# Edge gather of a graph network's third layer: six chunks in eight groups fetched by one-hot matmuls, attribute products two chunks at a time

**Profiler page.** One profiled execution on the slowest core, in us unless ns is written; L12 is line 12 of the kernel. 1 busy time (PEld: TensorE's weight loads), 2 busy tenths in 40 slices (PEclk: granted clock), 3 DMA queues, 4 the chain that ended last, 5 costly groups with the idle time before them and its releaser, 6 DMA issues. The chain is left out here.

```text
span 5198.9 us, 131296 instructions
## 1 busy us (share of the span) xinstructions
PE 4676.6 (90%) x34377; PEld 3270.3 (63%) x34377; DVE 3423.3 (66%) x11586; ACT 2029.1 (39%) x4573; POOL 2901.2 (56%) x2940
## 2 busy tenths in 40 slices
PE   4999999999999999798978888888889888699878
PEld 2666666666666665598865555555555555499778
DVE  6788888888888885433445556555555555588844
ACT  4666666666666665211321111111111111133411
POOL 5777777777777775000017777777777777400000
PEclk9999999999999997699989999999999998755589
DMA  3333333333333332387866666666666666577378
GB/s 81 105 105 102 104 105 102 105 105 102 104 105 103 103 105 79 152 320 284 300 223 185 189 192 183 196 189 184 197 189 184 196 187 185 155 199 199 109 309 310
DMA packets 763319, 861.61 MB, mean 166 GB/s; under 512 B 494524, under 2 KB 599699, under 8 KB 738083
## 3 DMA queue, kind: packets, MB, share of 16 engines
q1 hardware_dynamic: 655494, 761.33, 45.2%
q0 software_dynamic: 93664, 96.10, 9.9%
q10 hardware_dynamic: 14078, 3.21, 0.3%
HBM read 583.78 MB, written 276.48 MB: 165 GB/s over the span
## 5 line engine op out<-in xcount | busy, mean ns | idle before, releaser
L188 POOL DMA_INDIRECT e_rows<-tab_t,e_idx x1411 | 1371.3, 972 | 1041.7 <-DMA e_idx<-in_src_l 611.9
L188 POOL DMA_INDIRECT l_comb<-in_x_rows,l_idx x1516 | 1525.9, 1007 | 486.2 <-issue 460.4
L1744 PE MATMUL e_g<-y,e_hot_rows 128*128 128x448 bf16 x4221 | 973.1, 384 | 198.6 <-DVE e_hot_rows L1802 198.1
L1744 PEld LDWEIGHTS e_g<-y,e_hot_rows 128*128 128x128 bf16 x4221 | 415.6, 104 | 601.4 <-issue 324.9
L1769 ACT ACTIVATE e_sq<-e_h 128x256 f32<-128x256 f32 x403 | 168.0, 417 | 1478.4 <-DVE e_h L1832 1472.3
L1832 DVE TENSOR_TENSOR e_h<-e_p,e_rows 128x256 f32<-128x256 f32 x403 | 171.1, 425 | 705.1 <-DMA e_rows<-tab_t,e_idx 638.4
L943 ACT CAST l_chunk_counts<-l_ps_c 128x784 bf16<-128x784 f32 x403 | 327.2, 812 | 624.2 <-PE l_ps_c L816 593.9
L1721 PEld LDWEIGHTS e_p<-w_e1e,e_att 64*128 64x128 f32 x3224 | 400.8, 192 | 209.8 <-issue 209.8
L664 DVE TENSOR_SCALAR l_hot_key<-l_iota_k,keys 128x392 bf16<-128x392 f16 x1612 | 524.7, 326 | 0.0
L1721 PE MATMUL e_p<-w_e1e,e_att 64*128 64x64 f32 x3224 | 454.9, 283 | 46.6 <-DVE e_h L1832 23.7
L1247 PE MATMUL gs_ps<-y,gs_blocks 128*128 128x192 bf16 x4802 | 424.9, 250 | 41.6 <-DMA gs_blocks<-counts 40.6
(11 more groups left out here) (284 smaller groups left out, 6724.3 us busy)
## 6 DMA issues: line engine op xcount, KB each, us to landing
gs_blocks<-counts SPq DMA_DIRECT2D x98, 1568.0 KB, 8.1
counts<-l_win_counts SPq DMA_DIRECT2D x403, 294.0 KB
e_blk<-counts SPq DMA_DIRECT2D x49, 1568.0 KB
turned_counts<-e_turned_b SPq DMA_DIRECT2D x49, 1568.0 KB
r_blocks<-turned_counts SPq DMA_DIRECT2D x49, 1568.0 KB, 8.3
h_edges<-e_h SPq DMA_DIRECT2D x403, 176.0 KB
e_h<-h_edges SPq DMA_DIRECT2D x201, 352.0 KB, 3.5
e_att<-in_att_t SPq DMA_DIRECT2D x403, 128.0 KB
```

The source lines that it names most:

```text
L188: nc.gpsimd.indirect_dma_start(out=to[:, k, s, 0:D], out_offset=None, in_=tab, in_offset=bass.IndirectOffsetOnAxis(ap=idx[:, at:at + 1], a ...
L1744: last = nc.tensor.matmul(ps_g[m % 2][:, 0:STEP * D].rearrange("p (b f) -> p b f", f=D), hot_rows[:, m % 2, a, :], y3[0][:, a * STEP:(a + ...
```

**Timings so far.**

| what | value |
|---|---|
| time, median of 3 runs | 5203.9 us (5197.91 to 5205.78) |
| the profiled execution: its time / its span | 5200.71 us / 5198.9 us |
| busy, whole span: TensorE / VectorE / ScalarE / GpSimd | 4676.6 (90%) / 3423.3 (66%) / 2029.1 (39%) / 2901.2 us (56%) |
| 3200 to 4300 us, inside the third layer's first loop: TensorE / VectorE / GpSimd busy | 952.74 / 648.44 / 836.34 us |
| the same stretch: TensorE's granted clock, DMA share | 0.92, 0.67 |
| 100 to 1500 us, inside the first layer's loop: TensorE's granted clock | 1.00 |
| gathers of the third layer's first loop | 1411, mean 972 ns |

**Task.**

```python
# third layer: x is (6250, 64), edge_attr is (206250, 64), row/col are the edges' source and target nodes
msg  = mlp(concat([x[row], edge_attr]), W1, b1, g1, be1)   # h = . @ W1 + b1; batch norm over all edges; h * sigmoid(h)
sums = segment_sum(msg, col);  agg = sums / max(cnt, 1)
out  = mlp(concat([x, agg]), W2, b2, g2, be2)
# first layer: messages from x[row], x[col], edge_attr_32 through two gelu products, summed by col
```

**Patch.** In the third layer's first loop the last chunk of groups 2, 3, 4, 6, 7 and 8 (the 8th is the next round's group 0) of each round is fetched by one-hot matmuls, 300 chunks instead of 201; so a round gathers 26 chunks instead of 28. The 126 matmuls of a round are spread over its eight steps, 15 or 16 in each (84 before, 12 or 9 in a step). One-hot rows have six buffers instead of two, and the products three banks instead of two. The attributes lie in DRAM with two chunks on 128 partitions, and W1e stands twice on the diagonal of a 128 by 128 weight, so that a group takes two products of 128 columns instead of four of 64. The first layer's loop gets five gathered groups from the stage ahead instead of eight and gathers the other three itself; the clearing of a part of `comb_t` moves from VectorE to ScalarE.

```diff
+    BEGUN = 5
-    NHY = NG // 2
+    PICKED = (2, 3, 4, 6, 7, 8)
+    NHY = len(PICKED) * (NG // RING)
...
-        w_e1e = sb("w_e1e", [D, D])
+        w_e1e = sb("w_e1e", [2 * D, 2 * D])
...
-                for k in range(RING):
+                for k in range(BEGUN):
                     gather_group(idx0, k, comb0, P["x_rows"], s_rows0[k])
...
+                    for k in range(BEGUN, RING):
+                        gather_group(idx, k, comb, x_rows, s_rows[k])
                     for k in range(RING, PEEL * RING):
                         step(0, k)
...
-                nc.vector.memset(comb_t[64:ATT, :, :], 0.0)
...
+                nc.scalar.activation(comb_t[64:ATT, :, :].rearrange("p k n -> p (k n)"), ones_sq[64:ATT, 0:1].to_broadcast([ATT - 64, RING * GE]), ACT.Copy, scale=0.0).then_inc(cleared, 1)
...
-            hot_rows = sb("e1_hot_rows", [128, 2, STEP, LANES], bf16, c)
+            hot_rows = sb("e1_hot_rows", [128, len(PICKED), STEP, LANES], bf16, c)
-            ps_g = [c.enter_context(nc.psum_tensor(f"e1_g{k}", [128, 512], fp32)) for k in range(2)]
+            ps_g = [c.enter_context(nc.psum_tensor(f"e1_g{k}", [128, 512], fp32)) for k in range(3)]
+            PER = len(PICKED)
+            BANK, BANK_BACK = (0, 1, 2, 0, 1, 2), 3
+            SPREAD = (0, 16, 32, 47, 63, 79, 95, 110, 126)
...
-            att = sb("e1_att", [D, RING, GE], ctx=c)
+            att = sb("e1_att", [2 * D, RING, GE // 2], ctx=c)
...
+            def pick_at(i, r):
+                p = i * PER + r
+                return None if isinstance(p, int) and not 0 <= p < NHY else p
+            def picked_here(i, k):
+                at = (i, PICKED.index(k)) if k in PICKED else (i - 1, PER - 1) if k + RING in PICKED else None
+                return at if at and pick_at(*at) is not None else None
...
-                    gather_group(idx, k, rows, tab_t2, s_rows[k], SUB - k % 2)
+                    gather_group(idx, k, rows, tab_t2, s_rows[k], SUB - 1 if picked_here(i, k) else SUB)
...
-                    for s in range(SUB):
-                        last = nc.tensor.matmul(ps_p[k % 2][:, s * D:(s + 1) * D], att[:, k, s * LANES:(s + 1) * LANES], w_e1e[:, :], start=True, stop=True)
+                    for s in range(SUB // 2):
+                        last = nc.tensor.matmul(ps_p[k % 2][:, s * 2 * D:(s + 1) * 2 * D], att[:, k, s * LANES:(s + 1) * LANES], w_e1e[:, :], start=True, stop=True)
...
-                    pick(i, k // 2 + 1, k % 2)
+                    pick(i, k)
+                def pick(i, k):
+                    for t in range(SPREAD[k], SPREAD[k + 1]):
+                        r, (a, q) = t // (STEP * 3), divmod(t % (STEP * 3), 3)
+                        p = pick_at(i, r)
+                        if p is None:
+                            return
+                        if a == 0 and q == 0:
+                            pe.wait_ge(built, done(p))
+                            pe.wait_ge(chosen, done(p - BANK_BACK))
+                            pe.sem_inc(pe_turn, 1)
+                        last = nc.tensor.matmul(ps_g[BANK[r]][:, 0:STEP * D].rearrange("p (b f) -> p b f", f=D), hot_rows[:, r, a, :],
+                                                y3[0][:, a * STEP:(a + 1) * STEP, q * D:(q + 1) * D], start=a == 0 and q == 0, stop=a == STEP - 1 and q == 2)
+                        if a == STEP - 1 and q == 2:
+                            last.then_inc(picked, 1)
...
-                    if k % 2:
+                    if picked_here(i, k):
                         choose(i, k)
...
-                    if k % 2:
-                        heat(i, (k + 3) // 2)
+                    if k in (0, 2, 3, 4):
+                        heat(i, (2, None, 3, 4, 5)[k])
+                    if k in (6, 7):
+                        heat(i + 1, k - 6)
...
+    arrays["att64_t"] = np.ascontiguousarray(att64.reshape(-1, 2, lanes, 64).transpose(1, 3, 0, 2).reshape(128, -1))
```

More of the change, by code:

```diff
@@ L230, in build @@
                 (b_g2[:, :], P["L1_gnn_b2"].unsqueeze(0).to_broadcast([128, D])),
-                (w_e1x[:, :], P["L2_gnn_W1"][0:D, :]), (w_e1e[:, :], P["L2_gnn_W1"][D:2 * D, :]),
+                (w_e1x[:, :], P["L2_gnn_W1"][0:D, :]), (w_e1e[0:D, 0:D], P["L2_gnn_W1"][D:2 * D, :]), (w_e1e[D:2 * D, D:2 * D], P["L2_gnn_W1"][D:2 * D, :]),
                 (row_b1[:, :], P["L2_gnn_b1"].unsqueeze(0).to_broadcast([128, D])),
@@ L305, in _ @@
                 nc.vector.memset(w_c1a[0:1, :], 0.0).then_inc(cleared, 1)
+                nc.vector.memset(w_e1e[:, :], 0.0)
                 nc.vector.memset(unit[:, :], 0.0).then_inc(cleared, 1)
@@ L578, in step @@
                                     sp.wait_ge(built, done(n - FIRST - 2))
-                                j = sp.snap(n * 2 + 1) if not isinstance(n, int) else n * 2 + 1
+                                j = sp.snap(n * 3 + 1) if not isinstance(n, int) else n * 3 + 1
                                 at = place_of(k, 5)
@@ L692, in choose @@
                         dve.sem_inc(dve_turn, 1)
-                        nc.vector.scalar_tensor_tensor(out=masked[:, :, :], in0=iota_b[:, :].unsqueeze(2).to_broadcast([128, STEP, D]), scalar=picked_b[:, bass.ds(n * 2 + 1, 1)],
+                        nc.vector.scalar_tensor_tensor(out=masked[:, :, :], in0=iota_b[:, :].unsqueeze(2).to_broadcast([128, STEP, D]), scalar=picked_b[:, bass.ds(n * 3 + 1, 1)],
                                                        in1=ps_g[at][:, 0:STEP * D].rearrange("p (b f) -> p b f", f=D), op0=ALU.is_equal, op1=ALU.mult).then_inc(chosen, 1)
@@ L779, in _ @@
                 pe.wait_ge(w_loaded, 64)
-                pe.wait_ge(cleared, 1)
+                pe.wait_ge(cleared, 2)
                 def general():
@@ L914, in _ @@
             def _(act):
-                act.wait_ge(cleared, 1)
+                nc.scalar.activation(comb_t[64:ATT, :, :].rearrange("p k n -> p (k n)"), ones_sq[64:ATT, 0:1].to_broadcast([ATT - 64, RING * GE]), ACT.Copy, scale=0.0).then_inc(cleared, 1)
+                act.wait_ge(cleared, 2)
                 act.wait_ge(w_loaded, 64)
@@ L1586, in build @@
             chain, moments, root_in, root_out = sem("chain"), sem("moments"), sem("root_in"), sem("root_out")
-            s_key = [sem(f"key{k}") for k in range(4)]
+            s_key = [sem(f"key{k}") for k in range(len(PICKED))]
             built, picked, chosen, placed = (sem(n) for n in ("built", "picked", "chosen", "placed"))
-            key_rows = sb("e1_key_rows", [128, 4, LANES], fp16, c)
-            hot_rows = sb("e1_hot_rows", [128, 2, STEP, LANES], bf16, c)
+            key_rows = sb("e1_key_rows", [128, len(PICKED), LANES], fp16, c)
+            hot_rows = sb("e1_hot_rows", [128, len(PICKED), STEP, LANES], bf16, c)
             masked = sb("e1_masked", [128, STEP, D], ctx=c)
-            ps_g = [c.enter_context(nc.psum_tensor(f"e1_g{k}", [128, 512], fp32)) for k in range(2)]
+            ps_g = [c.enter_context(nc.psum_tensor(f"e1_g{k}", [128, 512], fp32)) for k in range(3)]
+            PER = len(PICKED)
+            BANK, BANK_BACK = (0, 1, 2, 0, 1, 2), 3
+            SPREAD = (0, 16, 32, 47, 63, 79, 95, 110, 126)
+            assert SPREAD[-1] == PER * STEP * 3
             BATCH = 7
@@ L1631, in each_group, with rows_landed @@
                     step(turns + k // RING, k % RING, False)
-            def pick_at(i, m):
-                i, m = i + m // 4, m % 4
-                return i, m, i * 4 + m
+            def pick_at(i, r):
[4 more added lines that the diff above has]
+                return at if at and pick_at(*at) is not None else None
+            def rows_landed(i, k):
+                if k + RING in PICKED:
+                    return i * 48 + 64
+                if k in PICKED:
+                    return (i + 1) * 48 + (16 if isinstance(i, int) and picked_here(i, k) is None else 0)
+                return (i + 1) * 64
             def batches(k):
@@ L1646, in _, with keys_of @@
                     sp.dma_start(idx[:, k * SUB:(k + 4) * SUB], group_cols(P["src_l"], k, 4)).then_inc(s_idx[k // 4], 16)
-                def keys_of(i, m):
-                    _, m, j = pick_at(i, m)
-                    if isinstance(j, int) and j >= NHY:
+                def keys_of(i, r):
+                    p = pick_at(i, r)
+                    if p is None:
                         return
[L1652 to L1655, removed]
+                    if not isinstance(p, int) or p >= PER:
+                        sp.wait_ge(built, done(p - PER))
+                    p = sp.snap(p) if not isinstance(p, int) else p
+                    sp.dma_start(key_rows[:, r, :], hot_keys[bass.ds(p, 1), :].to_broadcast([128, LANES])).then_inc(s_key[r], 16)
                 def step(i, k, turning):
@@ L1660, in step @@
                     if isinstance(g, int) and g == 0:
-                        keys_of(0, 0)
-                        keys_of(0, 1)
-                    if k % 2:
-                        keys_of(i, (k + 3) // 2)
```

(54 more changed lines are left out.)

**Estimate beforehand.** The prediction took GpSimd's gathers to bound the third layer's first loop, with TensorE close behind. It summed 5203.9 - 73 (loop) - 16 (start) to about 5115 us, range 5068 to 5165 us.

**After the run.** The kernel now needs 2.9% less time.

The changed kernel takes 5050.0 us (5037.71 to 5063.42) against 5204.84 us in the same session: ratio 0.9705, 95% interval 0.9691 to 0.9719, that is 146 to 161 us less.

The account below looks back on a forecast made before the run.

Parts of the forecast that it names:

- GpSimd bounds the loop: Third layer's first loop: GpSimd issues gathers without waiting, 1.27 us each, 28 gathers making a round of 35.6 us.
- two gathers less are worth 127 us there: Third layer's first loop: 26 gathers make a round of 33.0 us, which over 50 rounds would give back 127 us.
- a round of 34.1 us: Third layer's first loop: expected round after the change with waits included, saving 1.45 us x 50 = 73 us.
- waits of about one microsecond on both sides: Third layer's first loop: picked chunks and one-hot rows ready just before use, costing about one microsecond a round.
- TensorE's 32.7 us: Third layer's first loop: TensorE's estimated work in a changed round, about 32.7 us against 28.5 before.
- 25 us for the picking matmuls: Third layer's first loop: 126 picking matmuls a round on TensorE, about 0.20 us each, about 25 us.
- 0.55 us for the paired product: Third layer's first loop: estimated TensorE time for a group's wider attribute passes, 4.4 us a round.
- The rival, TensorE's clock: Third layer's first loop: TensorE keeps losing its clock after waits, at 0.92 a 37.1 us round, 5265 us; slower chance 0.05.
- The start, forecast at 16 us: Ahead of the first layer: twelve gathers fewer end GpSimd about 15 us sooner, clearing leaves VectorE; together 16 us.

**Why the gain was larger than the forecast.**

**The main cause.** The third layer's first loop goes at the rate at which GpSimd issues gathers, and the change takes 99 of 1411 away. The loop took 1784.2 us before and 1653.1 us after, 1.264 and 1.260 us for each gather. With two gathers in each round put back into a tile that nobody reads, and all of the new matmul and vector work kept, the loop took 1795.6 us (1.272 us for each gather) and the kernel 5198.19 us against 5050.0 us. So it is the gathers that carry the loop's gain of 131.1 us; of the rest, the earlier start by itself measured 12 us. The Trainium skill's page "DMA: Bandwidth & Descriptors", section "SWDGE vs HWDGE vs iDMA", says that the descriptors of a DMA that GpSimd issues, direct or indirect, are computed by software on GpSimd's own cores. The trace agrees in that a gather keeps GpSimd busy for 0.96 us and the next begins 0.30 us later, without waiting for the data: the first layer's gathers, issued in the same way, landed 2.6 us after their issue (median, kernel before).

**Right: GpSimd bounds the loop, and two gathers less are worth 127 us there.** The forecast reckoned 26 x 1.27 = 33.0 us for a round; the loop's length gives 1653.1 / 403 x 8 = 32.8 us, and the loop became 131.1 us shorter.

**Wrong: a round of 34.1 us, for waits of about one microsecond on both sides.** This step took 54 of the 127 us away; without it the forecast's own sum is 5203.9 - 127 - 16 = 5061 us, 11 us above the measured time. Its main fault is where the waits were put. TensorE's 32.7 us and one microsecond would be 33.7 us and GpSimd's 33.0 us with it 34.0 us; either way the round was set above the 33.0 us of the gathers, as if waits between TensorE and VectorE held the gathers up. The trace shows no such wait: in 400 us of the changed loop GpSimd's idle time was 96.4 us, all of it issue. TensorE did wait, 24.1 us in 400 us or 2.0 us in a round, but for attributes and for transposes to be copied out, and not for one-hot rows as the forecast had it: those waits came to 198.1 us in the loop before and to nothing after. VectorE waited 7.7 us in the whole loop for picked products. TensorE's waits fall into the room that its own work leaves under GpSimd's 32.8 us. With one gather left out in every group, the same work of TensorE and VectorE, waits included, took 31.0 us a round (a single execution; TensorE waited 8.3 us in 400 us there). That is the number that the forecast should have set against 33.0.

The step also has a mis-sized term, which by itself cost nothing, as 32.7 us still lies under 33.0: TensorE's work is 30.3 to 30.8 us. From start to start, 126 picking matmuls at 0.19 us are 23.9 us, 49 transposes 3.1 us and eight groups' products at 0.44 us 3.5 us, together 30.5 us; TensorE's busy share of 0.94 gives 30.8 us of 32.8; and with the products of one chunk each, where TensorE had no idle time, a round took 33.4 us, of which the paired ones save 8 x (0.83 - 0.44) = 3.1 us, so 30.3 us. The forecast had 25 us for the picking matmuls, because 2.43 us for 12 of them, divided by 12, holds about 0.2 us that a run has only once, and 0.55 us for the paired product, an estimate that measured 0.44 us.

**The rival, TensorE's clock, did not come about.** The forecast feared that TensorE, near its limit, would keep the 0.92 granted before and make the kernel slower. Before, TensorE stood idle for 3.48 us ahead of a run of 12 picking matmuls; they took 4.64 us instead of 2.43, and the granted clock from 3222.5 to 3227.2 us was 0.50, the lower of its two levels, where it had been 1.00 from 3212.0 to 3217.4 us. After, TensorE's waits are about one microsecond each (1.2 us at the longest from 3200 to 3600 us), and the granted clock was 1.00 from 2900 to 4100 us. Nor is the clock the cause of the gain: with the two gathers put back it was 0.97 in that stretch, above the 0.92 of before, and the loop was 11 us longer than before.

**What the paired products do.** Alone on the kernel before they changed nothing (5199.87 us, ratio 0.9988, interval 0.9974 to 1.0002): TensorE was not the bound, and its waits for one-hot rows grew from 40.5 to 68.0 us in 400 us. In the changed kernel they are needed: with one chunk per product, TensorE's round of 33.4 us passes GpSimd's 32.8 us, and the kernel took 5087.23 us, 37 us more. The old attribute tile of 64 partitions in the changed kernel, the spreading of the picking matmuls over the steps and the added buffers were not tried by themselves.

**The start, forecast at 16 us.** Twelve gathers moved from ahead of the first layer into its loop, and a clearing moved from VectorE to ScalarE. Alone on the kernel before this gave 12 us (6 to 18 by the interval), with the first layer's first message product 19.8 us sooner. The term was sized about right.

**What to carry to other kernels.**

When a loop's engines run decoupled by a ring, as here, a round costs the largest of their times: add waits only to the engine that is the bound, and check for the others whether work and waits together fit under it (31.0 us under 32.8 here). Price a run of equal instructions by the difference between two lengths of run (1.87 us for 9 matmuls, 2.43 us for 12), not by dividing one run by its count, when two engines end within a tenth of each other. Moving work from a bound engine to another also needs room there: here the paired products, worth nothing alone, kept TensorE under GpSimd.

A row that is full of work and issue does not yet name the bound. With one chunk per product GpSimd's row was as full (306.0 us of work and 94.5 us of idle time in 400 us) as in the changed kernel, while TensorE had no idle time at all. Ask whom the engine that needs both of them waits for (there VectorE waited 39.1 us for TensorE's product and 4.4 us for gathers, in the changed kernel 66.3 us for gathers and not for the product), or take work out of one engine and time the loop.

**What the runs showed of the hardware beside this.**

- On 128 partitions a pass of the fp32 product took about the same time with 64 columns (eight in 0.83 us) and with 128 (four in 0.44 us), 0.10 and 0.11 us. So half as many passes of twice the width is close to half the time.
- The eight passes on 64 partitions of the kernel before took 1.04 us to the next start, those on 128 partitions 0.83 us. In the kernel before, the weight load began with the first matmul (both at 3202.13 us, after 0.37 us without a load); in the changed kernel with one chunk per product, on 128 partitions, it began 0.19 us ahead of it (3208.56 and 3208.75 us). Why it may start ahead there was not tried.
